# Two decoder layers on one core: second attention pair by pair, and a reordered routing stage with fp32 logits

### What is the reference?

```python
# layer 0, mixture of experts
logits = x_flat @ gate_w.T                       # 8 experts
scores = softmax(logits); topk_ids = top_k(scores, 2)
w = scores * one_hot(topk_ids).sum(axis=1)
h = silu(g) * u                                  # g, u: gate and up products of each expert
out = einsum('neh,ne->nh', expert_out, w)
shared = silu(x_flat @ shared_gate_w.T) * (x_flat @ shared_up_w.T) @ shared_down_w.T
out = out + sigmoid(x_flat @ shared_expert_gate_w.T) * shared
# layer 1, cross-attention
q = x @ Wq.T + bq; k = c @ Wk.T + bk; v = c @ Wv.T + bv
attn = softmax(einsum('bse,bte->bst', q, k))
attended = einsum('bst,bte->bse', attn, v)
```

### What does the change do?

Logits are made from an fp32 copy of the transposed tokens (`x_keep` on ScalarE, two buffers) with one fp32 product per tile instead of three fp32r products of split parts; the gate weights are read unsplit. Filler products whose result is not used (`keep_warm`) stand around the last `x_turn`. `x_turn(1)` and `x_turn(2)` are issued earlier on TensorE. On VectorE the four `one_hots` stand together, on TensorE all 32 `table` products stand together after `up(3)`; `products` and four `hid_low` (moved from GpSimd to VectorE) follow them. `combine(0)` moves forward into the shared-expert loop. In the second attention each engine's step now does one pair: turn and projection of pair g, values of pair g-1, scores and softmax numerator of pair g; `combine(g+1)` follows `add_v(g-1)` on VectorE. On GpSimd the rstd of the last norm is made for pairs 0 to 5 in one operation after the gathers.

Cut: the sizes of tiles, the moves of the gate weights and of a bias buffer to other tiles, and the removed prologue of ScalarE. `...` marks what is left out.

```diff
...
@@ -181,7 +182,7 @@
         rstd = sb("rstd", [P, NT])
-        minus_half = sb("minus_half", [P, 2])
+        minus_half = sb("minus_half", [P, NT])
         xn_all = sb("xn_all", [P, NT, P])
@@ -232,6 +233,7 @@
+        xq_f = (ctxT_, sb("xq_f", [P, QW]))
         gl = sb("gl", [P, NT, 8])
...
@@ -514,15 +522,11 @@
             def logits(q):
-                pe.wait_ge(S["gxT_hi"], q + 1)
-                pe.wait_ge(S["gxT_lo"], q + 1)
+                pe.wait_ge(S["gxT_kept"], q + 1)
                 for i in range(QT):
                     at = (q * QT + i) * 16
-                    o = ps[:, 4, at:at + NGATE]
-                    hi, lo = (a[:, q, i * P:(i + 1) * P] for a in (xq_hi, xq_lo))
-                    pe.matmul(o, hi, w_hi[:, W_GATE:W_GATE + NGATE], start=True, stop=False)
-                    pe.matmul(o, hi, w_lo[:, W_GATE:W_GATE + NGATE], start=False, stop=False)
-                    mm = pe.matmul(o, lo, w_hi[:, W_GATE:W_GATE + NGATE], start=False, stop=True)
+                    mm = pe.matmul(ps[:, 4, at:at + NGATE], xq_f[q % 2][:, i * P:(i + 1) * P],
+                                   route[:, R_GATE:R_GATE + NGATE], start=True, stop=True)
                 mm.then_inc(S["gl_done"], 1)
@@ -634,26 +638,29 @@
             pe.wait_ge(S["diff_ready"], 2 * NT)
+            pe.wait_ge(S["expert_in"], 32)
             x_turn(0)
             turn(NT - 1, 1)
+            x_turn(1)
             values(NT - 2, 0)
-            x_turn(1)
+            x_turn(2)
             values(NT - 1, 1)
             out_proj(NT - 3, 1)
+            logits(0)
             out_proj(NT - 2, 0)
+            logits(1)
             out_proj(NT - 1, 1)
-            x_turn(2)
-            logits(0)
-            logits(1)
+            logits(2)
+            keep_warm(8, 5)
             x_turn(3)
-            logits(2)
+            keep_warm(6, 5)
             logits(3)
             pe.wait_ge(S["w_low"], NT)
-            pe.wait_ge(S["expert_in"], 32)
-            pe.wait_ge(S["expert_in"], 32)
+            pe.wait_ge(S["gxT_lo"], 3)
             gate(0)
...
             gate(1)
+            pe.wait_ge(S["gxT_lo"], NQ)
             up(1)
@@ -661,18 +668,15 @@
             shared_down(1)
-            table(0, 8)
             up(3)
-            table(8, 16)
+            table(0, NPICK)
             gate(4)
-            table(16, 24)
+            shared_down(2)
             up(4)
-            table(24, 32)
             gate(5)
-            shared_down(2)
-            up(5)
             shared_down(3)
             y_back(0)
+            up(5)
             shared_down(4)
@@ -730,6 +734,8 @@
                 pe.wait_ge(S["aexp_done"], g + 1)
+                if g == 0:
+                    pe.wait_ge(S["sh_added"], 3)
                 if after(g, 1):
@@ -738,45 +744,28 @@
                 pe.wait_ge(S["apT_kept"], g + 1)
+                if g == 1:
+                    pe.wait_ge(S["sh_added"], NQ)
                 if after(g, 2):
...
-            def keep_warm(n, bank):
...
-                for _ in range(n):
-                    pe.matmul(ps[:, bank, 0:PW], w_hi[:, 0:P], w_hi[:, 0:PW], start=True, stop=True)
...
-            def attend1(g, s, _):
-                if inside(g + 1, NPAIR):
-                    scores1(g + 1, 1 - s)
-                if inside(g, NPAIR):
-                    p1_turn(g, s)
...
-                if inside(g, NPAIR):
-                    values1(g, s)
-                if inside(g + 3, NPAIR):
-                    q1_turn(g + 3, 1 - s)
-                if inside(g + 3, NPAIR):
-                    q1_proj(g + 3, 1 - s)
+            def attend1(g):
+                q1_turn(g, g % 2)
+                if g >= 1:
+                    p1_turn(g - 1, 1 - g % 2)
+                    values1(g - 1, 1 - g % 2)
+                q1_proj(g, g % 2)
+                scores1(g, g % 2)
...
             pe.wait_ge(S["prod_done"], NCH)
-            q1_turn(0, 0)
             y_back(3)
-            q1_proj(0, 0)
-            pe.wait_ge(S["sh_added"], NQ)
-            q1_turn(1, 1)
-            scores1(0, 0)
-            q1_proj(1, 1)
-            q1_turn(2, 0)
-            q1_proj(2, 0)
-            for g in range(NPAIR - 2):
-                attend1(g, g % 2, g // 2)
+            for g in range(NPAIR):
+                attend1(g)
@@ -824,14 +813,11 @@
             ff_turn(0)
-            scores1(NPAIR - 1, 1)
-            p1_turn(NPAIR - 2, 0)
+            p1_turn(NPAIR - 1, 1)
             keep_warm(4, 1)
-            values1(NPAIR - 2, 0)
             ff_up(0)
-            p1_turn(NPAIR - 1, 1)
+            values1(NPAIR - 1, 1)
             ff_turn(1)
-            values1(NPAIR - 1, 1)
             pe.wait_ge(S["adiff"], NPAIR)
@@ -942,6 +928,12 @@
+            def x_keep(q):
+                act.wait_ge(S["gxT_done"], q + 1)
+                if q >= 2:
+                    act.wait_ge(S["gl_done"], q - 1)
+                act.copy(xq_f[q % 2][:], ps[:, X_BANK[q], :]).then_inc(S["gxT_kept"], 1)
...
             def route_exp():
@@ -986,10 +978,14 @@
+            x_keep(0)
+            attend(NT, 0, NT // 2)
+            x_keep(1)
             x_high(0)
-            attend(NT, 0, NT // 2)
+            x_keep(2)
             x_high(1)
             x_high(2)
+            x_keep(3)
             x_high(3)
@@ -1040,26 +1036,17 @@
-            def attend1(g, s, _):
-                if inside(g, NPAIR):
-                    keep_p1T(g, s)
-                if inside(g + 1, NPAIR):
-                    exps1(g + 1, 1 - s)
-                if inside(g + 3, NPAIR):
-                    q1_high(g + 3, 1 - s)
-                    q1_keep(g + 3, 1 - s)
+            def attend1(g):
+                q1_high(g, g % 2)
+                if g >= 1:
+                    keep_p1T(g - 1, 1 - g % 2)
+                q1_keep(g, g % 2)
+                if g == NPAIR - 1:
+                    ff_high(0)
+                exps1(g, g % 2)
             keep_y(NQ - 1)
-            q1_high(0, 0)
-            q1_keep(0, 0)
-            q1_high(1, 1)
-            exps1(0, 0)
-            q1_keep(1, 1)
-            q1_high(2, 0)
-            q1_keep(2, 0)
-            for g in range(NPAIR - 2):
-                attend1(g, g % 2, g // 2)
@@ -1102,12 +1089,11 @@
-            ff_high(0)
-            keep_p1T(NPAIR - 2, 0)
-            exps1(NPAIR - 1, 1)
+            for g in range(NPAIR):
+                attend1(g)
+            keep_p1T(NPAIR - 1, 1)
             ff_n(0)
             ff_high(1)
-            keep_p1T(NPAIR - 1, 1)
             ff_gelu(0)
...
@@ -1467,9 +1454,8 @@
             normalise(NPAIR - 2, 0, "gxn_last", "rstd1")
+            normalise(NPAIR - 1, 1, "gxn_last", "rstd1")
             x_low(2)
-            normalise(NPAIR - 1, 1, "gxn_last", "rstd1")
-            x_low(3)
@@ -1477,6 +1463,7 @@
             route_diff()
+            x_low(3)
             route_first()
@@ -1486,16 +1473,20 @@
             one_hots(0)
-            products(2)
             one_hots(1)
-            products(3)
             one_hots(2)
             one_hots(3)
-            products(4)
+            products(2)
             ids_out()
             block_experts()
+            products(3)
+            hid_low(2)
+            products(4)
+            hid_low(3)
             products(5)
+            hid_low(4)
             add_shared(0)
+            hid_low(5)
             for s in range(NBLK + 3):
@@ -1510,6 +1501,8 @@
                     add_shared(1)
+                if n == NCH - 2:
+                    combine(0)
@@ -1545,19 +1538,18 @@
-            def attend1(g, s, _):
-                if inside(g + 3, NPAIR):
-                    combine(g + 3)
-                if inside(g + 1, NPAIR):
-                    diffs1(g + 1, 1 - s)
-                if inside(g, NPAIR):
-                    sums1(g, s)
-                if inside(g + 3, NPAIR):
-                    normal1(g + 3, 1 - s)
-                if inside(g - 1, NPAIR):
+            def attend1(g, s):
+                normal1(g, s)
+                if g == 0:
+                    add_shared(3)
+                else:
+                    sums1(g - 1, 1 - s)
+                q1_low(g, s)
+                if g >= 1:
                     add_v(g - 1, 1 - s)
-                if inside(g + 3, NPAIR):
-                    q1_low(g + 3, 1 - s)
+                if g + 1 < NPAIR:
+                    combine(g + 1)
+                diffs1(g, s)
@@ -1565,20 +1557,9 @@
-            combine(0)
             add_shared(2)
-            normal1(0, 0)
-            combine(1)
-            q1_low(0, 0)
-            normal1(1, 1)
-            add_shared(3)
-            diffs1(0, 0)
-            q1_low(1, 1)
-            combine(2)
-            normal1(2, 0)
-            q1_low(2, 0)
-            for g in range(NPAIR - 2):
-                attend1(g, g % 2, g // 2)
+            for g in range(NPAIR):
+                attend1(g, g % 2)
@@ -1649,11 +1630,10 @@
             ff_low(0)
-            attend1(NPAIR - 2, 0, NPAIR // 2 - 1)
```

(60 more changed lines are left out.)

### What does the profiler show before the change?

The page is one execution under the profiler, slowest core; times in us unless marked ns, Lnnn a source line. Parts: engine busy times, 40 slices in busy tenths (PEclk is TensorE's granted clock), DMA queues, the critical chain, the costliest instruction groups (busy, mean ns, idle before and its releaser), DMA issues.

```text
span 352.3 us, 8257 instructions
## 1 busy us (share of the span) xinstructions
PE 264.8 (75%) x2762; PEld 223.2 (63%) x2762; DVE 259.0 (74%) x684; ACT 174.1 (49%) x383; POOL 179.5 (51%) x234
## 2 busy tenths in 40 slices
PE   5688578887787969959999999723754576587954
PEld 4587455665566948839999987422533355487854
DVE  5899769999998387524666755665766766999992
ACT  3668466666662051225666644403322236568761
POOL 2545727898875017187776705476755345430000
PEclk9989969999999566978999999955555559999998
DMA  7115300103101100012443451111110000000001
GB/s 250 52 32 197 159 2 4 60 3 87 31 0 33 32 1 0 0 32 67 107 106 96 98 72 40 37 30 40 45 30 22 16 2 0 2 1 31 17 31 45
DMA packets 14145, 16.78 MB, mean 48 GB/s; under 512 B 2288, under 2 KB 11504, under 8 KB 13984
## 3 DMA queue, kind: packets, MB, share of 16 engines
q1 hardware_dynamic: 11840, 11.72, 10.7%
q0 software_dynamic: 2272, 4.66, 6.1%
HBM read 11.72 MB, written 4.65 MB: 46 GB/s over the span
## 4 chain that ended last, share of the span: by engine, by line
DVE 39%; PE 22%; issue 19%; POOL 12%; DMA 4%; ACT 2%; DVEq 0%; SPq 0%; POOLq 0%; ACTq 0%
POOL arena_f L1766 5%; DVE arena_f L1232 5%; DVE xn L1164 4%; POOL arena_f L1774 4%; DVE rowmax L1222 4%; DVE arena_f L1608 3%; DMA arena_f<-xn_rows,ids 3%; DVE arena_f L1627 2%; PE ps L455 2%; DVE moments L1148 2%; POOL rstd L1676 2%; PE ps L578 2%; DVE arena_f L1598 2%; PE ps L442 2%; DVE xT_lo L1169 2%
## 5 line engine op out<-in xcount | busy, mean ns | idle before, releaser
L1766 POOL DMA_INDIRECT arena_f<-xn_rows,ids x39 | 37.1, 950 | 13.4 <-issue 13.4
L1774 POOL DMA_INDIRECT arena_f<-y_rows,slot_u x32 | 31.7, 992 | 20.1 <-DMA y_rows<-arena_f 11.4
L1676 POOL TENSOR_TENSOR rstd<-veps,minus_half 128x2 f32<-128x2 f32 x32 | 22.9, 715 | 29.9 <-DVE veps L1157 26.9
L1169 DVE TENSOR_TENSOR xT_lo<-ps,xT_hi 128x128 fp32r<-128x128 f32 (+1 forms) x63 | 21.5, 342 | 15.4 <-ACT xT_hi L974 7.1
L336 PE MATMUL ps<-xT_hi,w_hi 128*128 128x256 f32 x48 | 15.9, 332 | 13.1 <-issue 7.5
L1164 DVE TENSOR_SCALAR xn<-x,mv,rstd 128x128 f32<-128x128 f32 x32 | 16.1, 571 | 11.2 <-POOL rstd L1676 10.9
L629 PE MATMUL ps<-down_x,arena_f 128*128 x156 | 23.9, 275 | 0.1
L1427 DVE TENSOR_TENSOR arena_f<-arena_f,ps 128x176 f32<-128x176 f32 x39 | 13.2, 338 | 13.5 <-ACT arena_f L980 10.1
L909 ACT ACTIVATE arena_f<-arena_f 128x1024 f32<-128x1024 f32 x16 | 16.9, 1057 | 12.1 <-DVE arena_f L1232 12.1
L904 ACT COPY arena_f<-ps 128x512 f32<-128x512 f32 x32 | 17.4, 589 | 10.4 <-PE ps L455 10.4
L1222 DVE TENSOR_REDUCE rowmax<-ps 128x8 f32<-128x512 f32 x32 | 20.5, 682 | 1.4 <-PE ps L442 1.4
(11 more groups left out here) (204 smaller groups left out, 925.1 us busy)
## 6 DMA issues: line engine op xcount, KB each, us to landing
y_rows<-arena_f SPq DMA_DIRECT2D x39, 64.0 KB
arena_f<-in_moe SPq DMA_DIRECT2D x4, 496.0 KB, 3.9
down_x<-in_down SPq DMA_DIRECT2D x1, 1408.0 KB, 7.9
arena_f<-in_ctx SPq DMA_DIRECT2D x8, 128.0 KB, 2.3
xn_rows<-xn_all SPq DMA_DIRECT2D x4, 256.0 KB, 3.3
out<-x SPq DMA_DIRECT2D x8, 128.0 KB, 1.9
x<-in_x SPq DMA_DIRECT2D x1, 768.0 KB, 6.2
arena_f<-xn_rows,ids POOLq DMA_INDIRECT x39
```

Of the source, the lines that this page charges most:

```text
L1169: return dve.tensor_tensor(out, src, high.bitcast(F32), ALU.subtract).then_inc(S[done], 1)
L1676: pool.tensor_tensor(rstd[:, cols], veps[:, cols], minus_half[:], ALU.pow).then_inc(S[f"rstd{norm}"], 1)
L1766: pool.indirect_dma_start(xg[:, b % 4], None, xn_d, bass.IndirectOffsetOnAxis(ap=ids[:, b:b + 1], axis=0)).then_inc(S[f"xg_in{b % 4}"], 16)
L1774: pool.indirect_dma_start(y_g[:, j], None, y_d, bass.IndirectOffsetOnAxis(ap=slot_u[:, j:j + 1], axis=0)).then_inc(S[f"yg_in{g % 2}"], 16)
```

### What were the times without the change?

| what | value |
|---|---|
| time, median of 3 runs (lowest to highest) | 353.19 us (351.79 to 354.33) |
| time of the profiled execution | 354.3 us |
| its span, first to last instruction | 352.3 us |
| mean granted TensorE clock | 0.855 |
| busy: TensorE / VectorE / ScalarE / GpSimd | 264.8 / 259.0 / 174.1 / 179.5 us |
| chain that ended last: VectorE, TensorE, issue, GpSimd | 39%, 22%, 19%, 12% |

### What was predicted before the run?

The prediction took two serial stretches to bound the time: routing up to the first gather, and the second attention's step chain. Its sum was 353.2 - 5.5 + 10.5 - 1 = about 357 us, range 347 to 364.

### Faster or slower?

The kernel now needs 5.0% more time.

The changed kernel takes 370.73 us (median of four runs, 368.89 to 371.56) where the kernel before took 352.92 us beside it; the ratio is 1.050, with a 95% interval of 1.044 to 1.055. It is slower by 17.8 us. Any kernel here has some executions at a lower granted clock that take a few per cent longer; they are not compared. The profiled execution took 368.9 us and has a span of 367.0 us, against 354.3 and 352.3 us before; the mean granted TensorE clock fell from 0.855 to 0.819. TensorE is busy for 271.3 us, VectorE for 263.3, ScalarE for 175.9 and GpSimd for 172.4: almost the work of before, spread over a longer time.

A forecast was written before the change was run, and what follows sets the result against it.

The forecast's parts named there:

- a chain of 9.1 us: Second attention: each one-pair step is serial from normalise to rstd; with a 6.5 us first step, costs about 10.5 us.
- Net gain about 5.5 us: Routing: earlier logits, less the extra copies, plus one-hot and table savings and part of GpSimd's lead shorten it by 5.5 us.
- the first token gather: Routing: starts at 151.55 us in the kernel before, and everything after it was said to hang on it.
- GpSimd's lead: Gathers after routing: larger since GpSimd makes no low parts before gathering; counted only in part, without a size.
- The extra ScalarE copies: End of the first attention: they stand ahead of its last tiles and cost about 2 us.
- One-hots and table without products between save 2 us more: Routing, between logits and gathers: keeping these operations together was counted as a further 2 us gain.
- what the blocks can follow: Gathered blocks: only this part of GpSimd's lead counts, as TensorE owes shared-expert work behind the table; no size given.
- Fewer logits products: Routing: a third as many, without a split low part ahead, help bring the logits 3 to 5 us earlier.
- a clock kept up: Routing: a TensorE clock held high was to help bring the logits 3 to 5 us earlier.
- the 1 us counted: Start of the feed-forward after the second attention: less work in flight gives back about 1 us.

### Why was the prediction wrong in size?

**The main cause of the slowdown, foreseen and nearly right in size.** The second attention went from a pipeline three pairs deep to one pair per step. The prediction said that a step would be a chain of 9.1 us, the first step 6.5 us, and that the stage would cost about 10.5 us. Steps of 8.97 us and a first one of 6.5 us were measured, and the stage grew from 50.3 to 60.5 us. The kernel before with the new attention alone took 362.5 us against 353.6, about 9 us more. The cause is the order on VectorE, where `combine(g+1)`, which starts the way to the next pair, stands behind `add_v(g-1)`, which waits for TensorE's values. With `combine` put ahead of `add_v` in the changed kernel and nothing else, the step fell from 8.97 to 7.13 us, the stage from 60.5 to 49.5 us, and the time from 370.73 to 357.18 us. This order accounts for most of the 17.8 us.

**The step that failed: "Net gain about 5.5 us" in the routing stage.** The second attention began 5.7 us later instead of 5.5 earlier, and this 11 us error is most of the distance from the 357 us predicted to the 370.73 measured. The prediction let everything after hang on the first token gather. That gather came 0.9 us earlier, and yet the first gathered block was turned on TensorE 8.7 us later: the blocks hung on the work owed on TensorE ahead of that turn. The kernel before with the new logits alone took 355.43 us, and with the new one-hot and table order alone 358.64 us: 1.7 and 5 us of loss where gains were counted. The sum itself was loose: its stated terms, a gain of 3 to 5 us less 2 us, and 2 us more, give 3 to 5 us, and the rest of the 5.5 had to come from GpSimd's lead, for which no size was given. Two of its terms were wrong, and a third came out at its low end.

- The extra ScalarE copies were charged 2 us. The last normalise of the first attention came 6.4 us later. ScalarE's copy of the third quarter has its buffer only once `logits(0)` is done, and the cast that VectorE waits for stood behind it; and on TensorE logits stood between the output projections. The charge is about the copies' own time (four of 0.6 us) and leaves out what each waits for. With the new logits alone, but the casts moved ahead of the waiting copy, and logits and filler products off the way of the projections and of the last turn, the kernel took 351.2 us instead of 355.43. The Trainium skill, PSUM — Partial Sum Buffer, section Engine vs sequencer instructions, says that the queues of ScalarE, VectorE and GpSimd are strictly first in, first out; the trace agrees, with ScalarE idle for 3.42 us ahead of that copy and the cast right after it, though the tile for the cast had been turned more than 4 us earlier.
- "One-hots and table without products between save 2 us more" and the block stage "what the blocks can follow". From the first routing step to the token ids it took 23.8 us with this order alone, against 24.3 before, so about 0.5 us was saved and not 2: the products had filled time in which VectorE waited for TensorE anyway (its wait ahead of the ids grew from 0.96 to 3.80 us). The gathers began 3.6 us earlier there but went no further than four blocks, because their buffers are freed by turns on TensorE. The prediction named the work owed behind the table but gave it no price. It was a chain: `up` behind `shared_down`, which waits for a low part, which stands on VectorE behind `products`, which wait for the `up` before. With both `up` products ahead of their `shared_down`, the first block was turned 4.0 us earlier and the kernel took 354.58 us instead of 358.64. In both orders TensorE's clock was 0.50 behind the table, where it was 1.00 before the change; about 1.8 us of delay is an estimate for that, from products 0.43 us apart instead of 0.23, and it was not tried apart.
- Fewer logits products and "a clock kept up" were to bring the logits 3 to 5 us earlier. From last normalise to routing step the traces have 7.9 us before and 4.7 after, a gain of 3.2 us. One fp32 product of a tile is written as two matmuls in the trace; eight of them, four tiles, took 1.72 us at the low clock, where four tiles of three fp32r products take about 2.6. So a third as many products took two thirds of the time. The clock was not kept up: with the filler products it was 0.50 from 117 to 126 us, as it was from 117 to 122 us before.

**What does not explain it.** The clock in the second attention was 0.50 before, after, and in the version with steps of 7.13 us. The Trainium skill, TensorE: Matmul & The Clock Gate, section Part 1: The HAM clock gate (the "warmup" mystery), says that the throttled clock is the default state and that activity releases it; here TensorE stayed at the lower of its two levels, 1.2 GHz, both when it was busy for 6.36 of 10 us in that stage (before) and for 4.47 (after). No interaction of the parts is seen: the ratios of the attention, the logits and the table order alone give 1.031 x 1.005 x 1.014, which is 1.051, and with 1.025 for the attention 1.045, where the ratio measured is 1.050 (1.044 to 1.055).

**What was right beside it.** The end of the attention gave back a little, as foreseen, about half of the 1 us counted: from the last normalise to the first VectorE step of the feed-forward part it was 13.6 us before (280.93 to 294.52) and 13.1 after (296.71 to 309.80). Not foreseen was a gain ahead of it: with the new attention alone its first normalise came 2.2 us earlier, which the traces put down to `combine(0)`, moved from shortly ahead of it into earlier waits; this was not tried apart.

### What carries over to other kernels?

In a serial stage, find the instruction that starts the next round, and see what stands ahead of it on its own engine: work that waits for another engine does not belong there, even where its own duration is small. When work is moved out from between other work, ask first whether it had filled a wait, and then whether what is left behind goes hand to hand between two engines. A copy is priced by the wait it carries, which its duration does not show.

### What was not expected of the hardware?

- An fp32 product with a 128x128 stationary tile and 10 columns is two matmuls in the trace, one each 0.2 us at the low clock, as long as one fp32r product of the same size. Filler products of 256 columns started 0.21 us apart at the same clock (eight took 2.06 us), so the columns do not set this time; that the loading of the 128x128 tile sets it (each load 0.33 us busy, overlapping) is a guess. The Trainium skill, FP8 and Floating Point Precision, section TensorE Precision Notes, gives four passes for true fp32; the trace has two matmuls for each product and does not show how many passes either makes inside.
- GpSimd's power operation took 0.70 us for 128x2 elements and 2.27 us for 128x12. It is not a fixed cost, but one operation on six pairs is still half of six operations (4.2 us).
